# Evacuation and row normalisation moved from VectorE to ScalarE in a four-stream kernel, with a new order of its steps

## The chip, the core and the metric

The kernel runs on 1 core of one Trainium2 chip. The metric is the device time of one execution in microseconds (us). The engines are called PE (TensorE), DVE (VectorE), ACT (ScalarE), POOL (GpSimd) and SP (SyncE). Each works through its own list of instructions in order and waits on semaphores for the others.

## What is computed

64 sequences of 64 tokens and 256 channels pass through four layers:

- Layer 0: each sequence takes one of three small MLPs with a residual, chosen by an index, and is normalised by rows.
- Layer 1 (stream A below): `hd = gelu(x @ down_W.T + down_b)`, `he = hd @ expert_W[e].T + ...` with an expert of each sequence, `x = x + he @ up_W.T + up_b`, then a row normalisation with gamma and beta.
- Layer 2 (streams A, B and D): a second row normalisation scaled and shifted by an embedding of the timestep (`xm`), attention with 16 heads of 16 channels (`q`, `k`, `v`, a bias of 64x64 for each head, a mask), the output layer `x3 = xm + ctx @ Wo + bo`, a row normalisation, and a feed-forward part of 256 to 1024 to 256 channels with its residual.
- Layer 3 (stream C): a row normalisation, one over the tokens of a sequence, a softmax router that picks 2 of 8 experts for each token, and the experts' MLPs (256 to 1024 to 256), whose outputs are added to `x`.

A row normalisation is `(x - mean) / sqrt(var + 1e-5)` over the 256 channels of a token. Since the probabilities of attention sum to 1, adding the bias `bv` to each v row adds `bv` to each context row, and so `bv @ Wo` to each row of the output layer.

## The kernel before

It has three parts. The first (0 to some 250 us) is layer 0. The second (to some 1150 us) is layers 1 and 2 and the router. The third (to the end) loops over 71 tiles of 128 tokens for the experts of layer 3. The change is in the second part.

The second part works on 8 groups of 8 sequences (512 tokens). Four streams of work run one behind the other: in round i, stream A (layer 1, q, k, v) works on group i, B (attention, output layer, its normalisation) on group i-1, D (feed-forward) on group i-2 and C (layer 3's front and the router) on group i-3. There are 11 rounds. Rounds 3 to 7 hold all four streams; rounds 4 to 7 are a loop. What engines do in a round is cut into steps with names such as `A.r1`, and the list `ORDER` (line 58) is the order of the steps for every engine: each engine walks through `ORDER` and executes its own share of each step. So `ORDER` alone decides what is queued behind what.

PE writes into 8 banks of PSUM, four for A and D (`banks_a`) and four for B and C (`banks_b`). `FILLS` (line 64) says for each step which units it fills, in which bank, and which engine reads the unit and thereby frees it. `Units.wait_free` makes PE wait until the bank's earlier unit has been read.

The steps that matter here, with their lines in `kernel.py` before:

- `A.x1`: PE turns the input into columns (L661), ACT evacuates. POOL gathers the experts' weights `wsel` (L2014).
- `A.dn`, `A.ex`, `A.up`: layer 1's three matmuls. ACT does the gelu, DVE the two additions (L1382, L1387).
- `A.r1`: PE turns the result back into rows, units r10 and r11 (L652). DVE takes the statistics (L1358, L1361, L1363), POOL the power -0.5 (`rstd`, L2004), DVE normalises from PSUM (L1376), POOL multiplies by gamma and adds beta (L2021, L2023), DVE takes the second statistics from SBUF, POOL the power, DVE normalises again (L1396). All of this is one step.
- `A.x2`: PE turns the rows into columns, DVE computes `xm` and its split into a high and a low part (L1404 to L1414). `A.q`, `A.k`, `A.v0`, `A.v1`: the projections (PE L636, L719, L723). ACT evacuates q, DVE evacuates k with bias and head mask into `kbd` (L1423), and v with its bias row `bvrow` into `vbd` (L1435, L1439).
- `B.s0`, `B.s1`: scores (PE L739). DVE adds the bias to them and takes the maxima (L1448, L1454, L1456), POOL subtracts (L2038). `B.e0`, `B.e1`: the exponential on ACT. `B.m0`, `B.m1`: sums on DVE (L1461), the product on POOL (L2045). `B.t0`, `B.t1`: transposes (PE L751), `B.p0`, `B.p1`: context (PE L768), `B.o`: output layer (DVE L1473). `A.bias`, `B.bias`: POOL adds the mask to the loaded bias (L2031).
- `B.r2`: rows again (units r20, r21), statistics and normalisation like the first of `A.r1`. `D.r3` does the same behind the feed-forward part, with a copy of the rows to `xres` (L1493) between.
- `D.h3`: ACT evacuates the columns twice, DVE takes the difference `dlow` (L1481). `D.f1a` to `D.f1d`: the first layer, 12 matmuls each (PE L636) with two gelus on ACT. `D.f2a`, `D.f2b`: the second layer (PE L799).
- `C.h4`, `C.tok`, `C.hf`: normalisation over tokens (DVE L1502 to L1522, POOL L2051). `C.lg`: router (PE L815). `C.ge`, `C.ct`, `C.b2`, `C.hr`, `C.rk`: gates, biases, rows and ranks. `C.scat`: POOL scatters the rows to DRAM in 8 DMAs (L2058).

## Time and profile before

| | |
|---|---|
| median of 3 runs | 1668.42 us (1665.39 to 1669.65) |
| the profiled execution | 1670.17 us, of which the span of its instructions is 1668.4 us |
| busy over the span | PE 1308.4 us, DVE 1007.3, ACT 540.3, POOL 674.7 |
| first expert tile's first matmul | 1172.12 us |
| share of ACT that loads tables | 62 loads of 1283 ns |

The span counts from the first to the last instruction of the profiled execution. A busy time is the time in which an engine executes something; the rest of the span it waits. Where a row ends in brackets, the engine had been idle for that long before the row, and the instruction named had released it. PE's granted clock is given as a share of full speed.

### The profile page before, as it was taken

Reading aid. Unit: us, or ns where it says so; the run is one execution under the profiler, and the core shown is the slowest. Engines: PE = TensorE matmul, PEld = TensorE weight load, DVE = VectorE, ACT = ScalarE, POOL = GpSimd, SP = SyncE. Lnnn points to the kernel's source line nnn. Section 1 sums busy time; section 2 is a strip of 40 time slices with the busy share of each in tenths; the row PEclk is TensorE's granted clock in tenths of the full one; section 3 lists DMA queues with packets and bytes.
Section 4 is the critical chain, followed back from the end, with each engine's and each line's share of the span. In section 5 each row is a group of like instructions: output and inputs, shape, how many; then the busy total and the mean of one; then the engine's idle time right before and its main releaser. Section 6 shows DMA issues by size and latency. Waiting matters only on the chain.

```text
span 1668.4 us, 32824 instructions
## 1 busy us (share of the span) xinstructions
PE 1308.4 (78%) x9934; PEld 1093.2 (66%) x9935; DVE 1007.3 (60%) x2297; ACT 540.3 (32%) x1121; POOL 674.7 (40%) x677
## 2 busy tenths in 40 slices
PE   3787852547878878797797868752999999999994
PEld 3787751435555655655565455531999999999994
...
GB/s 184 62 48 41 49 38 76 39 26 39 26 39 39 26 39 41 60 38 63 38 25 25 38 26 13 240 26 71 208 196 205 193 192 197 207 191 193 201 202 143
DMA packets 152200, 158.65 MB, mean 95 GB/s; under 512 B 81226, under 2 KB 131016, under 8 KB 152072
## 3 DMA queue, kind: packets, MB, share of 16 engines
...
## 4 chain that ended last, share of the span: by engine, by line
PE 54%; DVE 16%; issue 7%; POOL 6%; ACT 2%; DMA 1%; SPq 1%; POOLq 0%; DVEq 0%; ACTq 0%
PE banks_b L1065 12%; PE banks_a L636 8%; PE banks_a L1052 8%; PE banks_b L1052 7%; PE banks_a L799 6%; PE banks_a L719 3%; PE banks_b L739 2%; PE banks_b L815 2%; POOL t_rstd L2051 1%; DVE dlow L1481 1%; POOL rows_in L2058 1%; DVE more L1519 1%; PE banks_b L751 1%; POOL sc L2045 1%; PE banks_a L1040 1%
## 5 line engine op out<-in xcount | busy, mean ns | idle before, releaser
L1065 PE MATMUL banks_b<-w2high,hid_h 128*128 x568 | 166.2, 293 | 0.0
L1940 DVE COPY xsT<-banks_a 128x256 f32<-128x256 f32 x71 | 30.2, 425 | 221.1 <-PE banks_a L1040 221.1
L1065 PE MATMUL banks_b<-w2high,hid_l 128*128 x568 | 160.4, 282 | 0.0
L1065 PE MATMUL banks_b<-w2low,hid_h 128*128 x568 | 160.3, 282 | 0.0
L799 PE MATMUL banks_a<-late,wff 128*128 128x512 f32 x256 | 125.3, 652 | 21.4 <-DVE early L1376 21.4
L1100 ACT ACTIVATE hid<-banks_a,b1c 128x128 f32<-128x128 f32 x288 | 82.4, 369 | 181.5 <-PE banks_a L1052 181.5
L1052 PE MATMUL banks_a<-xsT,w1slot 128*128 128x128 f32 x1152 | 136.3, 277 | 3.8 <-DMA w1slot<-L_cond_exp_w 3.8
L2038 POOL TENSOR_TENSOR sc<-sc,smx 128x1024 f32<-128x1024 f32 x32 | 63.3, 1998 | 182.4 <-DVE smx L1454 182.4
L1052 PEld LDWEIGHTS banks_a<-xsT,w1slot 128*128 128x128 f32 x1152 | 133.6, 194 | 4.2 <-issue 4.2
L2160 POOL DMA_INDIRECT sums<-ys,idxc x71 | 111.1, 1564 | 56.2 <-POOL idxc L2157 51.5
L1052 PE MATMUL banks_b<-xsT,w1slot 128*128 128x128 f32 x1120 | 130.8, 275 | 0.0
L1100 ACT ACTIVATE hid<-banks_b,b1c 128x128 f32<-128x128 f32 x280 | 80.2, 369 | 150.0 <-PE banks_b L1052 150.0
L1052 PEld LDWEIGHTS banks_b<-xsT,w1slot 128*128 128x128 f32 x1120 | 128.2, 192 | 0.0
L2157 POOL CAST idxc<-sc 128x1 uint32 (+1 forms) x71 | 13.3, 187 | 275.9 <-DVE ys L1962 273.6
L1100 ACT ACTIVATE late<-banks_a,colv 128x512 f32<-128x512 f32 x80 | 56.4, 706 | 185.2 <-PE banks_a L636 97.2
L799 PEld LDWEIGHTS banks_a<-late,wff 128*128 128x128 f32 x256 | 53.1, 211 | 88.0 <-issue 75.6
L1065 PEld LDWEIGHTS banks_b<-w2low,hid_h 128*128 128x128 f32 x568 | 108.5, 191 | 0.0
L1065 PEld LDWEIGHTS banks_b<-w2high,hid_h 128*128 128x128 f32 x568 | 108.3, 191 | 0.0
L1065 PEld LDWEIGHTS banks_b<-w2high,hid_l 128*128 128x128 f32 x568 | 108.3, 191 | 0.0
L1954 DVE TENSOR_TENSOR hid_l<-hid,hid_h 128x512 fp32r<-128x512 f32 x142 | 91.4, 685 | 0.0
L1100 ACT ACT_TABLE_LOAD x62 | 79.5, 1283 | 17.9 <-PE banks_a L948 12.3
L2058 POOL DMA_INDIRECT rows_in<-hrow,idx x64 | 67.5, 1054 | 32.6 <-issue 18.0
...
## 6 DMA issues: line engine op xcount, KB each, us to landing
...
w2raw<-L_cond_exp_w SPq DMA_DIRECT2D x8, 1024.0 KB, 13.2
...
```

Of the source, the lines that this page charges most:

```text
L636: last = mm(o, a, b, start=(k == 0), stop=(k == len(pairs) - 1))
L719: last = mm(o, xmT[:, k, b * S:(b + 2) * S], wv[:, k, :], start=(k == 0), stop=(k == 1))
L739: last = mm(PB[b * S:(b + 1) * S, r, pr * D + c * P:pr * D + (c + 1) * P], qT[rows, c, g * S:(g + 1) * S], kbd[rows, c, g, :, :].rearrange ...
L799: last = mm(ua.bank(f"g{c}"), wf2[:, k, ck(c)], fT[:, k, :], start=(k == 0), stop=(k == FC - 1))
L815: last = mm(ub.bank("lg")[:, n * NE:(n + 1) * NE], hfT[:, k, n * P:(n + 1) * P], wrt[:, k, :], start=(k == 0), stop=(k == 1))
L1052: last = mm(bank8(2 + 2 * k + h)[:, ck(f % 4)], w1slot[k][:, c, ck(f)], xsT[:, k, ck(c)], start=(c == 0), stop=(c == 1))
L1065: last = mm(bank8(6 + k)[:, 0:D], h[:, k, f, :], w[:, bass.ds(e * FC + f, 1), :].rearrange("p a n -> p (a n)"), start=(f + n == 0), stop=( ...
L1100: return nc.scalar.activation(out, src, func, **kw)
L1954: tt(hid_l[:, k, at, :], hid[:, k, at, :], hid_h[:, k, at, :].bitcast(F32), ALU.subtract)\
L2038: g.tensor_tensor(sc[:, pr, :, :], sc[:, pr, :, :], wide, ALU.subtract)\
L2058: g.indirect_dma_start(out=rows_in, out_offset=bass.IndirectOffsetOnAxis(ap=idx[:, n, k:k + 1], axis=0), in_=hrow[:, n, k, :], in_offset=N ...
L2160: g.indirect_dma_start(out=sums, out_offset=bass.IndirectOffsetOnAxis(ap=idxc[:, k:k + 1], axis=0), in_=ys[:, k, :], in_offset=None, compu ...
```

## The change

- k and v are evacuated by ACT instead of DVE: `a_k` and `a_v` go from the DVE block to the ACT block. For k, ACT multiplies by the head mask as scale and adds `bkh`, the bias times the mask, computed once. For v it only copies.
- v's bias is not added any more. `bo4 = bv @ Wo + bo` is computed once before the rounds (4 small matmuls on PE, one addition on DVE) and takes the place of `bo` in `B.o`. `bvrow` and its load go; `L2_cond_bv` joins the vectors loaded at the start.
- The three normalisations from PSUM go to ACT, as `out = rs * x + nm` with `nm = -mean * rs`. DVE computes `-mean` (one small instruction more in each), POOL multiplies it by `rs` (one more, behind a wait for its own power), and ACT does the four instructions in new steps `A.n1`, `B.n3`, `D.n4`. `D.n4` copies `xres` on ACT too.
- The second statistics and the second normalisation of A, both on DVE, become steps `A.s2` and `A.n2`. POOL's gamma and beta move to `A.n1`.
- `ORDER` is a new list. `READ_AT` tells `Units.read` that r10 to r31 are now read at the step of the normalisation, so that the counts match.

```diff
-ORDER = ["B.s0", "D.h3", "C.h4", "A.x1", "C.tok", "B.e0", "B.m0", "D.f1a", "D.f1b", "B.bias", "A.dn", "C.hf",
-         "B.t0", "A.ex", "C.lg", "B.s1", "C.ge", "A.up", "D.f1c", "B.e1", "C.ct", "B.p0", "B.m1", "C.b2", "A.r1",
-         "D.f1d", "C.rk", "D.f2a", "D.f2b", "A.bias", "B.t1", "D.r3", "B.p1", "C.hr", "B.o", "A.x2", "B.r2",
-         "A.q", "A.k", "C.scat", "A.v0", "A.v1"]
+ORDER = ["A.x1", "B.s0", "D.h3", "A.dn", "C.h4", "A.ex", "B.e0", "C.tok", "B.m0", "D.f1a", "B.bias", "D.f1b",
+         "D.f1c", "D.f1d", "C.hf", "A.up", "B.t0", "A.r1", "A.n1", "C.lg", "B.s1", "C.ge", "B.e1", "D.f2a",
+         "B.p0", "A.s2", "C.ct", "B.m1", "D.f2b", "C.b2", "B.t1", "D.r3", "A.n2", "B.p1", "B.o", "D.n4", "A.x2",
+         "C.hr", "B.r2", "C.rk", "A.q", "B.n3", "A.bias", "A.k", "A.v0", "C.scat", "A.v1"]
...
-         "A.up": [("u0", "dve", 2), ("u1", "dve", 3)], "A.r1": [("r10", "dve", 0), ("r11", "dve", 1)],
+         "A.up": [("u0", "dve", 2), ("u1", "dve", 3)], "A.r1": [("r10", "act", 0), ("r11", "act", 1)],
...
-         "A.k": [("k0", "dve", 2), ("k1", "dve", 3)], "A.v0": [("v0", "dve", 0), ("v1", "dve", 1)],
-         "A.v1": [("v2", "dve", 2), ("v3", "dve", 3)],
-         "B.o": [("o0", "dve", 1), ("o1", "dve", 2)], "B.r2": [("r20", "dve", 3), ("r21", "dve", 0)],
+         "A.k": [("k0", "act", 2), ("k1", "act", 3)], "A.v0": [("v0", "act", 0), ("v1", "act", 1)],
+         "A.v1": [("v2", "act", 2), ("v3", "act", 3)],
+         "B.o": [("o0", "dve", 1), ("o1", "dve", 2)], "B.r2": [("r20", "act", 3), ("r21", "act", 0)],
...
+READ_AT = {"A.r1": "A.n1", "B.r2": "B.n3", "D.r3": "D.n4"}
...
             def a_ex(i):
-                pe.wait_ge(sem("wsel_ready"), i + 1)
                 ua.wait_free(pe, i, "ex")
                 wait_apart(pe, *ua.read(i, "dn"))
+                wait_apart(pe, sem("wsel_ready"), i + 1)
...
+            def normalise(i, u, units, s, tag, out, lag=0):
+                act.wait_ge(sem(f"{tag}_rstd"), 2 * i + 2)
+                for n in range(TT):
+                    src = u.bank(units[n // 2])[:, (n % 2) * D:(n % 2 + 1) * D]
+                    last = acts(out[:, n, :], src, ACT.Identity, bias=nm[s][:, n:n + 1], scale=rs[s][:, n:n + 1])
+                    if n % 2:
+                        u.done(last, units[n // 2])
...
+            def d_n4(i):
+                act.wait_ge(*ua.filled(i + 2, "r31"))
+                if not (isinstance(i, int) and i == 0):
+                    act.wait_ge(sem("x_stored"), 16 * i)
+                act.wait_ge(sem("l4_rstd"), 2 * i + 2)
+                for k in range(2):
+                    last = acts(xres[:, 2 * k:2 * k + 2, :], ua.bank(f"r3{k}").rearrange("p (a d) -> p a d", a=2), ACT.Copy)
+                last.then_inc(sem("xres_ready"), 1)
+                normalise(i, ua, ["r30", "r31"], "D", "l4", n4row)
...
+            def a_k(i):
+                for c in range(2):
+                    act.wait_ge(*ua.filled(i, f"k{c}"))
+                    src = by_seq(ua.bank(f"k{c}"))
+                    for j in range(2):
+                        last = acts(kbd[:, c, :, j, :], src, ACT.Identity, bias=bkh[:, c, j:j + 1], scale=head_half[:, j:j + 1])
+                    ua.done(last, f"k{c}")
...
+                        if b1 < GB:
+                            last = acts(vbd[rows, b0:b1 + 1:2, :, j * HD:(j + 1) * HD], src, ACT.Copy)
...
+                if tag != "l2":
+                    ts(nm[s][:, :], mv[s][:, :, 0], -1.0, None, ALU.mult)
                 ts(ve[s][:, :], mv[s][:, :, 1], eps, None, ALU.add).then_inc(sem(f"{tag}_var"), 1)
...
             def a_r1(i):
-                normalise(i, ua, ["r10", "r11"], "A", "l1", nrow, EPS)
-
+                stats_of(i, ua, ["r10", "r11"], "A", "l1", EPS)
+
+            def a_s2(i):
                 v.wait_ge(sem("x2_ready"), i + 1)
                 stats(i, "A", [x2row[:, n, :] for n in range(TT)], "l2", EPS)
+
+            def a_n2(i):
                 v.wait_ge(sem("l2_rstd"), i + 1)
...
-                    ub.done(stt(x3T[:, c, :], ub.bank(f"o{c}"), col("L2_cond_bo", c), xmT[:, c, :], ALU.add, ALU.add), f"o{c}")
+                    ub.done(stt(x3T[:, c, :], ub.bank(f"o{c}"), bo4[:, c:c + 1], xmT[:, c, :], ALU.add, ALU.add), f"o{c}")
...
             def rstd(s, i, tag):
                 g.wait_ge(sem(f"{tag}_var"), i + 1)
                 g.tensor_tensor(rs[s][:, :], ve[s][:, :], mhalf[:, 0:TT], ALU.pow).then_inc(sem(f"{tag}_rstd"), 1)
+                if tag != "l2":
+                    wait_apart(g, sem(f"{tag}_rstd"), 2 * i + 1)
+                    g.tensor_tensor(nm[s][:, :], nm[s][:, :], rs[s][:, :], ALU.mult).then_inc(sem(f"{tag}_rstd"), 1)
```

How the new list moves instructions, at three places of the loop's round. A row has the line, the operation, what it writes from what, and the semaphores it waits for.

**PE, from the first layer of the feed-forward part to the second.** L636 and L644 are the matmuls: from `dhigh` and `whigh` for `D.f1a` to `D.f1d`, from `upT` for `A.up`. L652 and L660 are the transposes of `A.r1`, L815 and L823 `C.lg`, L739 and L747 `B.s1`, L799 and L807 `D.f2a`. Before:

```order
L815 MATMUL banks_b<-wrt,more 128x8 [waits b_read_by_act]
L739 MATMUL banks_b<-early 64x128 [waits b_read_by_act]
L636 MATMUL banks_a<-early,upT 128x512 [waits a_read_by_act]
L636 MATMUL banks_a<-dhigh,whigh 128x512 [waits a_read_by_act,h3_split]
L838 MATMUL banks_b<-ident,cmix 8x128 [waits b_read_by_dve,cmix_ready]
L652 MATMUL banks_a<-ident,early 128x128 [waits a_read_by_act]
L799 MATMUL banks_a<-late,wff 128x512 [waits a_read_by_dve]
```

Now:

```order
L644 MATMUL banks_a<-early,upT 128x512 [waits a_read_by_act]
L759 MATMUL banks_b<-ident,sc 128x128 [waits b_read_by_dve,probs_ready]
L660 MATMUL banks_a<-ident,early 128x128 [waits a_read_by_act]
L823 MATMUL banks_b<-wrt,more 128x8 [waits b_read_by_act]
L747 MATMUL banks_b<-early 64x128 [waits b_read_by_act]
L807 MATMUL banks_a<-late,wff 128x512 [waits a_read_by_act]
L776 MATMUL banks_b<-pT,early 32x64 [waits b_read_by_dve]
```

All of `D.f1a` to `D.f1d` now stand ahead of `A.up`. Behind `C.lg` and `B.s1` the second layer follows at once, and its first bank waits for ACT's `A.n1` instead of DVE.

**DVE, from the statistics of `A.r1` on.** L1376 and L1396 are the two normalisations. Before:

```order
L1363 TENSOR_SCALAR ve_A<-mv_A 128x4 [waits l1_step]
L1376 TENSOR_SCALAR early<-banks_a,mv_A,rs_A 128x256 [waits l1_rstd]
L1358 BN_STATS st_A<-early 128x6 [waits x2_ready]
L1361 BN_AGGR mv_A<-st_A 128x2 [waits l2_step]
L1363 TENSOR_SCALAR ve_A<-mv_A 128x4 [waits l2_step]
L1396 TENSOR_SCALAR early<-early,mv_A,rs_A 128x256 [waits l2_rstd]
```

Now:

```order
L1427 TENSOR_SCALAR nm_A<-mv_A 128x4 [waits l1_step]
L1428 TENSOR_SCALAR ve_A<-mv_A 128x4
L1559 COPY lgs<-banks_b 128x32 [waits b_filled]
L1486 TENSOR_TENSOR sc<-banks_b,early 128x4x2x128 [waits b_filled]
L1524 SCALAR_TENSOR_TENSOR more<-banks_a,colv,more 128x512 [waits a_filled]
L1421 BN_STATS st_A<-early 128x6 [waits x2_ready]
```

The first statistics, the second ones and the second normalisation (L1459, now behind `D.r3`'s statistics) stand apart, with `C.lg`, `B.s1`, `C.ge` and `D.f2a` between the first two.

**POOL, at the end of the round.** L2031 and L2071 add the mask, L2058 and L2098 are the scatter. Before:

```order
L2004 TENSOR_TENSOR rs_A<-ve_A,mhalf 128x4 [waits l2_var]
L2031 TENSOR_TENSOR early<-early,mspace 128x1024
L2004 TENSOR_TENSOR rs_D<-ve_D,mhalf 128x4 [waits l4_var]
L2004 TENSOR_TENSOR rs_B<-ve_B,mhalf 128x4 [waits l3_var]
L2058 DMA rows_in<-hrow,idx 33792x258 [waits idx_ready,b_read_by_act]
```

Now:

```order
L2043 TENSOR_TENSOR nm_D<-nm_D,rs_D 128x4 [waits l4_rstd]
L2040 TENSOR_TENSOR rs_B<-ve_B,mhalf 128x4 [waits l3_var]
L2043 TENSOR_TENSOR nm_B<-nm_B,rs_B 128x4 [waits l3_rstd]
L2071 TENSOR_TENSOR early<-early,mspace 128x1024
L2098 DMA rows_in<-hrow,idx 33792x258 [waits idx_ready,b_read_by_act]
```

`A.bias` went from beside the second normalisation of A to behind `B.r2`; the scatter and then the next round's `wsel` (now ahead of `B.s0`) follow it.

## Rows read from the trace of the kernel before

**Rows 1.** Busy by stretch: start:end, length, PE PEld DVE ACT POOL, clock, DMA share, GB/s.
```profile
382.90:466.50 83.60, 67.50 (x508) 45.06 (x508) 56.71 (x105) 25.70 (x32) 34.60 (x26) 0.89 0.20 32
...
760.60:859.60 99.00, 81.09 (x567) 55.77 (x567) 76.77 (x173) 31.73 (x41) 45.37 (x35) 0.83 0.22 42
...
958.60:1055.20 96.60, 73.29 (x519) 52.27 (x519) 64.31 (x148) 28.80 (x37) 34.96 (x24) 0.82 0.10 35
...
1046.00:1166.00 120.00, 59.75 (x226) 40.85 (x224) 64.25 (x201) 34.76 (x39) 47.60 (x32) 0.66 0.35 115
```

**Rows 2.** Timeline of PE, one loop round: start, length, what, [idle before <-releaser].
```profile
760.57 1.22 PE L636 MATMUL banks_a<-thigh,whigh 128*128 128x512 f32 x2 [3.56 <-DVE tlow L1414]
...
775.95 1.42 PE L739 MATMUL banks_b<-early 32*64 32x128 f32 x64
...
785.86 0.72 PE L636 MATMUL banks_a<-dhigh,whigh 128*128 128x512 f32 x2 [4.07 <-DVE dlow L1481]
...
802.52 3.58 PE L815 MATMUL banks_b<-wrt,more 128*128 128x8 f32 x16 [4.49 <-DVE more L1522]
...
806.46 2.34 PE L739 MATMUL banks_b<-early 32*64 32x128 f32 x64 [0.36 <-DVE lgs L1527]
...
817.64 0.60 PE L838 MATMUL banks_b<-ident,cmix 128*8 128x128 f32 x4
...
821.55 1.09 PE L652 MATMUL banks_a<-ident,early 128*128 128x128 f32 x8
...
829.31 16.55 PE L799 MATMUL banks_a<-late,wff 128*128 128x512 f32 x32 [3.56 <-DVE early L1376]
...
847.44 1.04 PE L652 MATMUL banks_a<-ident,more 128*128 128x128 f32 x8
...
853.84 1.04 PE L661 MATMUL banks_a<-ident,early 128*128 128x128 f32 x8
```

**Rows 3.** Timeline of DVE, the same round.
```profile
777.41 2.36 DVE L1448 TENSOR_TENSOR sc<-banks_b,early 128x1024 f32<-128x1024 f32 x2 [0.40 <-PE banks_b L739]
...
781.93 3.80 DVE L1481 TENSOR_TENSOR dlow<-late,dhigh 128x512 fp32r<-128x512 f32 x2
...
785.65 2.11 DVE L1502 BATCH_NORM_STATS2 st<-more 128x6 f32<-128x64 f32 x16
...
802.30 1.28 DVE L1468 COPY pT<-banks_b 128x512 f32<-128x512 f32 x2
...
817.52 1.41 DVE L1387 SCALAR_TENSOR_TENSOR early<-banks_a,colv,early 128x512 f32<-128x512 f32 x2
...
838.33 4.99 DVE L1396 TENSOR_SCALAR early<-early,mv_A,rs_A 128x256 f32<-128x256 f32 x4 [1.13 <-POOL rs_A L2004]
```

**Rows 4.** Timeline of POOL, the same round.
```profile
780.98 4.20 POOL L2038 TENSOR_TENSOR sc<-sc,smx 128x1024 f32<-128x1024 f32 x2 [7.27 <-DVE smx L1454]
...
838.26 4.26 POOL L2031 TENSOR_TENSOR early<-early,mspace 128x1024 f32<-128x1024 f32 x2
...
850.34 1.02 POOL L2004 TENSOR_TENSOR rs_D<-ve_D,mhalf 128x4 f32<-128x4 f32 x1 [7.82 <-DVE ve_D L1363]
```

**Rows 5.** Groups of POOL over five rounds: xcount | busy, mean ns | idle before.
```profile
L2058 POOL DMA_INDIRECT rows_in<-hrow,idx x32 | 31.3, 978 | 9.2 <-issue 9.2
...
L2014 POOL COPY wsel<-expT 64x64 f32 x40 | 10.4, 286 | 5.3 <-issue 5.2
```

**Rows 6.** Timeline of ACT: a q unit, a plain copy, two normalisations of the first part.
```profile
763.53 0.69 ACT L1100 ACTIVATE early<-banks_a,bq 128x512 f32<-128x512 f32 x1 [10.35 <-PE banks_a L636]
...
31.90 0.38 ACT L1100 ACTIVATE r_ins<-banks_a 128x256 f32<-128x256 f32 x1 [3.01 <-PE banks_a L974]
...
244.97 1.09 ACT L1100 ACTIVATE xmT<-r_outs,rnb,rrs 128x256 f32<-128x256 f32 x2 [6.01 <-DVE rnb L1823]
```

**Rows 7.** Timeline of PE, round 1 (streams A and B alone).
```profile
368.24 1.93 PE L768 MATMUL banks_b<-pT,early 128*32 128x64 f32 x64 [15.29 <-DVE pT L1468]
```

**Rows 8.** Line 1396 on DVE over the span: ns min/median/max.
```profile
L1396 DVE TENSOR_SCALAR early<-early,mv_A,rs_A x32: 399/1304/2215, 293.2 to 941.9; 128x256 f32<-128x256 f32 x32
```

More of the change, by code:

```diff
@@ L137, in wait_free @@
                 before = max(here)
-                who = self.units[before[1]][1]
-                last[who] = max(last.get(who, before), before)
-        for back, j in last.values():
+                _, who, _, _, at = self.units[before[1]]
+                last[who] = max(last.get(who, (-99, 0, 0)), (before[0], at, before[1]))
+        for back, _, j in last.values():
             pe.wait_ge(*self.read(i + back if back else i, self.units[j][0]))
@@ L223, in build @@
         b2e = sb("b2e", [NE, D])
-        g1row, be1row, bvrow = (sb(n, [P, D]) for n in ("g1row", "be1row", "bvrow"))
+        g1row, be1row = (sb(n, [P, D]) for n in ("g1row", "be1row"))
+        bo4 = sb("bo4", [P, DC])
+        bkh = sb("bkh", [P, DC, 2])
         mspace = sb("mspace", [P, B // 2 * S // 2])
@@ L1016, in _ @@
             r_down(NR - 1, 1)
+            pe.wait_ge(sem("setup_read"), 8)
+            pe.wait_ge(sem("l2_loaded"), 16 * len(W_L2))
+            for c in range(DC):
+                for k in range(2):
+                    last = mm(PS[:, c:c + 1], wo[:, k, ck(c)], col("L2_cond_bv", k), start=(k == 0), stop=(k == 1))
+            last.then_inc(sem("setup_filled"), 1)
             pe.wait_ge(sem("ry_ready"), NR)
@@ L1125, in a_q, with a_v @@
                     ua.done(acts(qT[:, c, :], ua.bank(f"q{c}"), ACT.Identity, bias=bq4[:, c:c + 1], scale=HD ** -0.5), f"q{c}")
+            def a_k(i):
[5 more added lines that the diff above has]
+                    ua.done(last, f"k{c}")
+            def a_v(i, units):
+                if isinstance(i, int) and i == 0 and units[0] == 0:
+                    act.wait_ge(sem("vbd_cleared"), 1)
+                for n in units:
+                    act.wait_ge(*ua.filled(i, f"v{n}"))
+                    for j in range(2):
+                        rows = slice(j * S, (j + 1) * S)
+                        src = ua.bank(f"v{n}")[rows, :].rearrange("p (b a j d) -> p b a j d", b=2, j=2, d=HD)[:, :, :, j, :]
+                        b0, b1 = (b + j for b in v_seqs(n))
+                        if b1 < GB:
+                            last = acts(vbd[rows, b0:b1 + 1:2, :, j * HD:(j + 1) * HD], src, ACT.Copy)
+                        else:
+                            for h, b in enumerate((b0, 0)):
+                                last = acts(vbd[rows, b, :, j * HD:(j + 1) * HD], src[:, h], ACT.Copy)
+                    ua.done(last, f"v{n}")
             def b_e(i, duo):
@@ L1370, in wait @@
                         v.wait_ge(*u.filled(i + lag if lag else i, units[n // 2]))
-                stats(i, s, srcs, tag, eps, wait)
-                if before:
-                    before()
-                v.wait_ge(sem(f"{tag}_rstd"), i + 1)
-                for n in range(TT):
-                    last = ts(out[:, n, :], srcs[n], mv[s][:, n, 0:1], rs[s][:, n:n + 1], ALU.subtract, ALU.mult)
-                    if n % 2:
-                        u.done(last, units[n // 2])
+                stats(i, s, halves(u, units), tag, eps, wait)
             def a_ex(i):
@@ L1488, in d_r3 @@
             def d_r3(i):
-                def keep():
-                    if not (isinstance(i, int) and i == 0):
-                        wait_apart(v, sem("x_stored"), 16 * i)
-                    for k in range(2):
-                        last = cp(xres[:, 2 * k:2 * k + 2, :], ua.bank(f"r3{k}").rearrange("p (a d) -> p a d", a=2))
-                    last.then_inc(sem("xres_ready"), 1)
-                normalise(i, ua, ["r30", "r31"], "D", "l4", n4row, EPS, keep, 2)
+                stats_of(i, ua, ["r30", "r31"], "D", "l4", EPS, 2)
             def c_tok(i):
@@ L1659, in setup_cols @@
                 v.wait_ge(sem("setup_read"), 1)
+                for c in range(DC):
+                    ts(bkh[:, c, :], head_half[:, :], col("L2_cond_bk", c), None, ALU.mult)
                 ts(bq4[:, :], colv[:, ROW["L2_cond_bq"]:ROW["L2_cond_bq"] + 2], HD ** -0.5, None, ALU.mult)\
```

69 lines of the change are left out of this document (30 added, 39 removed), and 2 rows, old and new, of the table VECS.

## The prediction

> **What bounds the kernel now.** I first read the busy time by stretch [rows 1]. In a loop round of 99.0 us PE is busy for 81.1 us and DVE for 76.8, POOL for 45 and ACT for 32. No engine is full, so the round is set by waits; but PE and DVE are both near enough to it that each wait of one for the other counts, and ACT has two thirds of its time free. Five full rounds lie between 466.5 and 958.6 us, 98.4 us each on average; round 2 has 83.6, the round behind the loop 96.6. Then I followed PE's timeline through one round [rows 2], since PE is the fullest. It idles four times for long, each time for DVE: 3.56 us before q (760.57) for `tlow`, 4.07 before `D.f1a` (785.86) for `dlow`, 4.49 before `C.lg` (802.52) for `C.hf`, 3.56 before `D.f2a` (829.31) for the normalisation of `A.r1`. A gap also costs behind itself: B.s1 takes 2.34 us at 806.46 where B.s0 took 1.42 at 775.95, so PE ran at its lower level. Last I read DVE and POOL over the same time [rows 3, 4]: `dlow` took 3.80 us while POOL subtracted (780.98), and the second normalisation 4.99 us for four instructions while POOL added the mask (838.26), where one such instruction takes 399 ns at best [rows 8].
>
> **The new round, in four pieces.** I walk the chain that ends last, with the durations of the rows; every hand-over that a row includes stays in.
>
> 1. From q to `D.f1a`: 25.3 us before (760.57 to 785.86) [rows 2]. q, k and v take PE 15.4 us, to 775.95. Now `A.x1` comes next. Its transposes are 1.0 us, and their bank waits for ACT's last v copies: 0.8 us. B.s0 is 1.4, DVE's share of it 4.5 (777.41 to 781.93), `dlow` 3.8 [rows 3], hand-overs 0.3. Sum 27.2. ACT's list here is q, `B.n3`, k, v: 1.4 + 2.1 + 2.8 + some 4 us in 15, so it keeps up but for the 0.8. `A.dn` and `A.ex` lie under DVE's work.
> 2. From `D.f1a` to `D.f2a`: 43.5 us before. Now the chain is DVE's own. `A.ex` 0.7, then `C.tok`, `B.m0` and `C.hf` as now, 16.6 us (785.65 to 802.30), `A.up` 1.4 (817.52) [rows 3], then PE's transposes of `A.r1` 1.1, `C.lg` 3.6, `B.s1` 2.3 [rows 2], hand-overs 0.4. Sum 26.1. The four steps `D.f1a` to `D.f1d`, some 11 us of PE, now run beside DVE's 16.6 instead of in front of PE's next work. `A.n1` is ready in time: the statistics of `A.r1` and POOL's power run beside `C.lg`. This is where the gain is, 17.4 us.
> 3. From `D.f2a` to `D.r3`: 18.1 us before (829.31 to 847.44). Now `B.p0`, `C.ct` and `C.b2`, 3.9 us (817.64 to 821.55), stand in it too [rows 2]. Sum 22.0.
> 4. From `D.r3` to q: 12.1 us before (847.44 to 859.58). Transposes and statistics 2.9, to POOL's 850.34, power 1.1 [rows 4], the new product 0.6, xres on ACT 1.4 (two of 0.69), four normalisations 2.1 [rows 6], the transposes of `A.x2` 0.6 for the half that waits, then DVE's `xm`: it took 4.7 us from the end of the transposes (853.84 + 1.04) to q at 859.6, and 4.5 with the first half done earlier. Sum 13.2. `A.n2` is not in this chain, if its four instructions take 1.6 us (399 ns each) now that `A.bias` no longer runs beside them.
>
> Sum: 27.2 + 26.1 + 22.0 + 13.2 = 88.5 us against 98.4, 9.9 less; five rounds give 50 us.
>
> **Prices that the trace does not show.** POOL's product of 128x4: between nothing, if it hides behind ACT, and the power's 1.02 [rows 4]; I take 0.6, since it is an easier operation behind one more wait. ACT's normalisation of 128x256: 0.38 as a plain copy to 0.69 as a whole 128x512 unit [rows 6]; I take 0.52, near the 1.09 for two with bias and scale tiles. k and v on ACT write scattered pieces: 0.38 to 0.69 each again, v 0.45. With all at the upper ends a round is 0.4 + 0.7 + 1.5 = 2.6 us longer, with all at the lower 1.5 shorter. DVE gets some 13 us of work less and three instructions of 0.1 us more; of this only what lay in the chain counts, and it is in the sum. The loads of ACT's tables fall from 7 to 4 in a round; they lie in idle time, so nothing. The setup of `bo4` and `bkh` and one more small load cost under 1 us once; the first expert tile does not wait for them.
>
> **The other rounds.** Round 1 lacks D and C. PE waits 15.29 us there at 368.24 [rows 7] for a copy that stands behind A's second normalisation on DVE; the new list puts `B.t1` ahead of `A.n2`. But POOL's gamma and beta, some 5 us, now stand ahead of the subtraction of `B.s1`: 10 us less. Round 2, without C, gains little for the same reason: 3 less. The round behind the loop is like a loop round without A: 9 less. The first A alone: the second normalisation without POOL beside it, 4.99 to 1.6, minus the product: 2.8 less. The last two rounds: two normalisations with product and xres in line, 2 more.
>
> Sum of all: 50 + 10 + 3 + 9 + 2.8 - 2 = 73 us. The profiled execution had 1670.2 us, so 1597 us at today's PE speeds.
>
> **The clock.** In the round the granted clock is 0.83 [rows 1], and q, which follows 3.56 us of idling, runs at the lower level of 1.2 GHz first: two matmuls begin 1.0 us apart (1.22 us for the first two at 760.57). In the new list PE has transposes of `C.hr`, `B.r2` and `C.rk` right ahead of q, the gap before `D.f1a` shrinks from 4.07 to some 2 us, and the one before `C.lg` goes mostly. If q runs at 2.4 GHz throughout, piece 1 loses 2.3 us; if `C.lg` and B.s1 do too, piece 2 loses 2. I take about a third of that, 10 us over seven rounds: 1587. This profiled execution lies 1.75 us above the median of the runs, so I say **1586 us** for the median, 82 us or 4.9% less.
>
> The Trainium skill, "TensorE: Matmul & The Clock Gate", Part 1, says that the slow level is the default and activity releases it; by it alone all of a denser round would be fast, and the time some 20 us lower than mine. The rows agree in direction (0.89 in round 2 with 67.5 us busy of 83.6, 0.66 in the thin stretch from 1046), but 0.83 stands at 81.1 of 99.0 busy, so short gaps cost out of proportion; I keep a third. The skill's "SBUF — State Buffer", section on the two separate sides, says that DVE and POOL share a port pair that one instruction locks whole. By it `A.n2` is cheap only while POOL has no large instruction beside it, and if POOL were late enough for its mask to meet `A.n2` again the sum would be 3.4 us a round higher. The 4.99 us beside 4.26 of POOL agree.
>
> **Rivals.**
>
> - *All at full speed.* The gaps close as walked and PE stays at 2.4 GHz in q, `C.lg` and B.s1: 4.3 us less a round than my walk, 1597 - 7 x 4.3 = 1567. This is what the rule of the clock gate in the Trainium skill, named above, would give. For it: round 2's 0.89. Against: the wait for `A.up` before `A.r1` remains, about 2.4 us.
> - *ACT becomes the engine that others queue for.* Its list now holds waits for POOL's product (`A.n1`, `D.n4`, `B.n3`) ahead of the exponentials, gelus and copies that PE needs, and POOL's list at the round's end is power, mask, scatter, `wsel`: 1.6 + 4.3 for the mask, 10 for eight scatters and 3 for `wsel` (busy and idle of both groups divided by their rounds) [rows 4, 5] before B.s0's subtraction, 19 us in all from some 2 us behind q on, where PE and DVE reach that point 22 us behind q. With 3 to 6 us more a round half of the gain goes: 1610 to 1635. For it: ACT goes from 32 to 43 us of busy time with tighter order. Against: 45 us stay free.
> - *The same time.* The chain is only shifted, DVE's 16.6 us pieces meet POOL elsewhere, and each gap reopens: 1668.
> - *Slower, by the clock.* The small gaps left (2.4 us before `A.r1`, the one before `D.f1a`, bank waits on ACT) are enough to drop PE to its lower level in most of the round. PE's work is 81.1 x 0.83 = 67 us at full speed, and some 7 us of gaps stay. The round gets longer than 98.4 when 67 / c + 7 > 98.4, that is at a clock c under 0.73. At 0.66 as after 1046 [rows 1] it is 108.5: five rounds give +50, the others +15, 1733. Against: PE is denser in the new round, and the thin stretch idles half of the time.
>
> **How the numbers follow.** Forecast (some gain of the clock, walk right within its bounds) 0.60; all at full speed 0.17; ACT or POOL in the way 0.15; same 0.03; slower by the clock 0.05. A measurement of this kernel can tell 0.3%, 5 us, from no change. So faster 0.92, same 0.03, slower 0.05. The range holds the forecast with its bounds (2.6 x 7 = 18 us up, 1.5 x 7 = 10 down) and most of the two cases beside it: 1560 to 1624.
>
> **What the profile should show.** A loop round of 85 to 89 us. `D.f1a` to `D.f1d` in one run beside DVE's `C.tok` to `C.hf`; PE's wait before `C.lg` under 1 us; `D.f2a` within 1 us of the end of B.s1; `A.n2` at 1.6 us. ACT 42 to 45 us busy a round, DVE 58 to 63. A clock over 0.83. My forecast is wrong if PE waits for ACT before `A.x1`, `D.f2a` or `A.x2` by more than 2 us each, if POOL's scatter or `wsel` ends last before B.s0's subtraction or `A.ex`, or if the clock falls.

## The result, and the profile after

The changed kernel takes 1554.87 us (median of 4 runs, 1554.01 to 1556.62) against 1669.04 for the kernel before (4 runs on the same chip): the ratio is 0.9319, with a 95% interval of 0.9300 to 0.9338. The forecast was 1586, with a range from 1560 to 1624: the direction holds and so does the walk through the round; the term for the clock does not (see below). The time lies 5 us below the range, and the gain is 114 us where 82 were forecast. The profiled execution took 1555.19 us, its span is 1553.5.

Busy time by stretch of the changed kernel (columns as in [rows 1]): round 2, one loop round, all five loop rounds (the five rounds 3 to 7, which have every step in them), the round behind the loop, and the last two rounds.

```profile
368.50:447.10 78.60, 66.78 (x509) 45.08 (x509) 39.52 (x81) 36.98 (x58) 34.83 (x29) 0.91 0.18 35
...
779.90:862.50 82.60, 72.03 (x570) 49.88 (x567) 61.98 (x149) 40.48 (x65) 45.66 (x38) 0.94 0.20 45
...
447.10:862.50 415.40, 366.12 (x2831) 252.54 (x2831) 310.03 (x734) 202.49 (x325) 220.37 (x182) 0.92 0.21 47
862.50:942.60 80.10, 64.36 (x520) 45.41 (x519) 52.34 (x131) 35.96 (x60) 39.54 (x29) 0.89 0.17 57
942.60:983.60 41.00, 34.74 (x155) 23.87 (x155) 16.96 (x82) 15.43 (x24) 10.72 (x10) 0.96 0.51 174
983.60:1055.60 72.00, 14.05 (x62) 10.47 (x63) 41.33 (x99) 19.84 (x19) 32.73 (x21) 0.50 0.24 75
```

The kernel before in the loop and in its last two rounds:

```profile
466.50:958.60 492.10, 403.94 (x2831) 278.00 (x2831) 384.34 (x861) 158.63 (x205) 219.13 (x167) 0.84 0.22 40
...
1055.15:1107.47 52.32, 43.45 (x154) 29.35 (x155) 20.18 (x87) 14.47 (x21) 11.71 (x11) 0.79 0.49 161
1107.47:1172.12 64.65, 14.07 (x63) 10.49 (x63) 38.11 (x99) 19.50 (x16) 33.36 (x20) 0.50 0.24 82
```

A loop round is 83.1 us on average (415.4 / 5) and was 98.4. PE runs the same matmuls (2831 records in both) in 366 us where it needed 404: the granted clock rose from 0.84 to 0.92. DVE lost 74 us and ACT gained 44 over the five. In the round shown below PE is idle for 10.6 of 82.6 us; in the walked one it was idle for 17.9 of 99.0. ACT also loads its tables less often, four times a round instead of seven (39 times in the whole kernel instead of 62), because its gelus and exponentials no longer alternate. The last round is the one that got longer, by 7.4 us.

PE through one loop round, columns as in [rows 2]:

```profile
779.92 0.73 PE L644 MATMUL banks_a<-thigh,whigh 128*128 128x512 f32 x2
...
793.66 0.66 PE L669 MATMUL banks_a<-ident,early 128*128 128x128 f32 x4 [0.35 <-ACT early L1114]
794.24 1.43 PE L747 MATMUL banks_b<-early 32*64 32x128 f32 x64
...
804.17 1.22 PE L644 MATMUL banks_a<-dhigh,whigh 128*128 128x512 f32 x2 [1.49 <-DVE dlow L1519]
...
822.87 1.09 PE L660 MATMUL banks_a<-ident,early 128*128 128x128 f32 x8 [1.44 <-DVE early L1447]
823.79 1.85 PE L823 MATMUL banks_b<-wrt,more 128*128 128x8 f32 x16
826.32 2.35 PE L747 MATMUL banks_b<-early 32*64 32x128 f32 x64 [0.67 <-DVE lgs L1559]
828.65 7.56 PE L807 MATMUL banks_a<-late,wff 128*128 128x512 f32 x16
...
839.15 0.60 PE L846 MATMUL banks_b<-ident,cmix 128*8 128x128 f32 x4 [1.91 <-DVE cmix L1590]
...
850.28 1.04 PE L660 MATMUL banks_a<-ident,more 128*128 128x128 f32 x8
...
861.08 1.09 PE L660 MATMUL banks_b<-ident,more 128*128 128x128 f32 x8 [1.72 <-ACT hrow L1114]
```

Of the four long waits of [rows 2] three are gone (q, `C.lg`, `D.f2a`), and the one before `D.f1a` is 1.49 us. The first two matmuls of q took 1.22 us and take 0.73; `C.lg` took 3.58 and takes 1.85: both now run at 2.4 GHz. `C.lg` does so in all five loop rounds, q in four; in the first of them, behind a gap of 2.99 us, q's first two still take 1.11 us. The four steps of `D.f1` stand in one run from 804.17 to 817.5, beside DVE's `C.tok` to `C.hf`. The new instructions, on DVE (A.n2), ACT (n3, two of v, xres) and POOL (the product):

```profile
853.08 1.38 DVE L1459 TENSOR_SCALAR early<-early,mv_A,rs_A 128x256 f32<-128x256 f32 x4
```
```profile
783.56 1.93 ACT L1114 ACTIVATE more<-banks_b,nm_B,rs_B 128x256 f32<-128x256 f32 x4
...
788.01 0.78 ACT L1114 ACTIVATE early<-banks_a 64x256 f32<-64x256 f32 x2
...
854.87 1.09 ACT L1114 ACTIVATE xres<-banks_a 128x512 f32<-128x512 f32 x2 [1.86 <-POOL nm_D L2043]
```
```profile
827.34 0.20 POOL L2043 TENSOR_TENSOR nm_A<-nm_A,rs_A 128x4 f32<-128x4 f32 x1
```

### The profile page after: what moved, and what is told of

Same layout as the page of the kernel before. It is cut to its first block, busy times and chain, and to the rows that moved or that the text cites. A ratio compares the mean times of both kernels' runs of the same rounds, so it can differ in the third digit from the quotient of the medians.

```text
span 1553.5 us, 32910 instructions
## 1 busy us (share of the span) xinstructions
PE 1252.9 (81%) x9942; PEld 1058.0 (68%) x9943; DVE 891.5 (57%) x2108; ACT 611.2 (39%) x1314; POOL 673.9 (43%) x702
## 4 chain that ended last, share of the span: by engine, by line
PE 52%; DVE 16%; issue 6%; POOL 6%; ACT 4%; DMA 1%; SPq 1%; DVEq 0%; POOLq 0%; ACTq 0%
PE banks_b L1079 13%; PE banks_a L1066 8%; PE banks_b L1066 8%; PE banks_a L644 6%; PE banks_a L807 4%; PE banks_a L727 3%; POOL t_rstd L2091 1%; DVE more L1551 1%; PE banks_b L747 1%; DVE t_mul L1547 1%; POOL sc L2085 1%; DVE dlow L1519 1%; DVE st_A L1421 1%; PE banks_a L669 1%; POOL rows_in L2098 1%
## 5 line engine op out<-in xcount | busy, mean ns | idle before, releaser
L807 PE MATMUL banks_a<-late,wff 128*128 128x512 f32 x256 | 121.8, 631 | 3.8 <-ACT early L1114 3.8
L1486 DVE TENSOR_TENSOR sc<-banks_b,early 128x1024 f32<-128x1024 f32 x32 | 37.7, 1219 | 113.7 <-PE banks_b L747 113.5
L807 PEld LDWEIGHTS banks_a<-late,wff 128*128 128x128 f32 x256 | 50.9, 205 | 65.0 <-issue 58.8
L2098 POOL DMA_INDIRECT rows_in<-hrow,idx x64 | 67.4, 1054 | 46.9 <-DVE idx L1607 23.2
## 6 DMA issues: line engine op xcount, KB each, us to landing
w2raw<-L_cond_exp_w SPq DMA_DIRECT2D x8, 1024.0 KB, 12.7
```

What stands on the lines that cost most here:

```text
L807: last = mm(ua.bank(f"g{c}"), wf2[:, k, ck(c)], fT[:, k, :], start=(k == 0), stop=(k == FC - 1))
L1486: last = tt(nat(sc[:, pr, :, :]), PB[:, :, pr * D:(pr + 1) * D].rearrange("p r (c x) -> p r c x", c=2), nat(bias[:, duo, pr, :, :]), ALU.add)
L2098: g.indirect_dma_start(out=rows_in, out_offset=bass.IndirectOffsetOnAxis(ap=idx[:, n, k:k + 1], axis=0), in_=hrow[:, n, k, :], in_offset=N ...
```

## The experiments

"Round" is the mean of the five loop rounds, from the starts of q in each trace. Each ratio is to the kernel before, run on the same chip beside it. A difference in us between two of the kernels is one between runs on different chips, on which the kernel before had medians of 1666.8 to 1670.7; up to 4 us of such a difference can be the chip's.

| kernel | median us | ratio, 95% interval | round us |
|---|---|---|---|
| after | 1554.87 | 0.9319, 0.9300 to 0.9338 | 83.1 |
| e1_old_order | 1736.64 | 1.0417, 1.0392 to 1.0442 | 107.6 |
| e9_old_order_unblocked | 1663.06 | 0.9987, 0.9959 to 1.0016 | 97.1 |
| e2_new_order_dve | 1600.46 | 0.9591, 0.9569 to 0.9612 | 92.2 |
| e4_norm_dve | 1600.47 | 0.9588, 0.9561 to 0.9616 | 92.2 |
| e3_kv_dve | 1556.18 | 0.9334, 0.9308 to 0.9359 | 83.1 |
| e12_f1_back | 1665.86 | 0.9984, 0.9968 to 1.0000 | 99.0 |
| e13_f1_back_ahead | 1595.42 | 0.9553, 0.9527 to 0.9579 | 88.7 |
| e11_bias_back | 1556.51 | 0.9337, 0.9310 to 0.9365 | 83.1 |
| e5_fill_before | 1647.61 | 0.9884, 0.9866 to 0.9901 | 94.6 |
| e6_fill_after | 1574.01 | 0.9442, 0.9426 to 0.9458 | 85.2 |
| e8_tail | 1543.40 | 0.9258, 0.9242 to 0.9273 | 83.1 |
| e10_tail_and_m1 | 1557.72 | 0.9343, 0.9317 to 0.9368 | 85.4 |

**Order against evacuation.** Three kernels, each the changed one but for a part.

```
 e1: ORDER of the kernel before, with
     "A.r1", "A.n1", "A.s2", "A.n2", "D.f1d", ...   "D.r3", "D.n4", "B.p1", "C.hr", ...   "B.r2", "B.n3", "A.q"
 e2: - ("r10", "act", 0) ... ("k0", "act", 2) ... ("v0", "act", 0) ...
     + ("r10", "dve", 0) ... ("k0", "dve", 2) ... ("v0", "dve", 0) ...   (steps n1, n3, n4, k, v on DVE; no product)
 e4: the same for r1, r2, r3 alone
```

> The evacuation moved to ACT as in the change, but every step in the order of the kernel before: A.n1, A.s2 and A.n2 right behind A.r1, D.n4 behind D.r3, B.n3 behind B.r2. Theory (the order brings the gain, ACT only lightens DVE's queue, and the normalisations are in line there as before): a loop round of 94 to 97 us against 98.4 before and 83.1 after, total 1640 to 1660. Rival (the evacuation brings it, DVE is the engine that is short): a round under 89 us, total under 1600, granted clock near 0.92 in it. The second normalisation should take 5 us again, since POOL's mask stands beside it again.

> The new order with its separate steps, but k, v, the three normalisations and the copy into xres on DVE, without POOL's product; v's bias stays folded. Theory (the order brings the gain): DVE has some 13 us more in a round of 83, of which k, v and B.n3 fall into its 12.55 us of idling behind q; what is in line is A.n1 (2.1 us) in piece 3 and D.n4 for ACT's. A round of 85 to 88 us, total 1570 to 1595. Rival (the evacuation brings it): a round over 93 us, total over 1630.

> The changed kernel with the normalisations and the copy into xres back on DVE, k and v on ACT, POOL's product gone. Theory: D.n4 and xres stand in line on DVE ahead of A.x2 (3.4 us against ACT's 3.0 and product 0.4) and A.n1 ahead of B.s1's sums, so 1 to 4 us more a round: total 1562 to 1585. Rival (nothing, because one product less pays for it): within 5 us of 1555.

e2 came out 68 us faster than before: the order alone, with all the work still on DVE. That is above my range by 5 us, and e4 is above its range by 15. The evacuation alone, in e1, is 68 us *slower* than before, which no forecast had. PE, ACT and POOL of e1 in one round:

```profile
863.67 16.14 PE L807 MATMUL banks_a<-late,wff 128*128 128x512 f32 x32 [4.73 <-ACT late L1114]
889.29 6.68 PE L644 MATMUL banks_b<-early,wat 128*128 128x512 f32 x8 [4.81 <-ACT early L1114]
```
```profile
859.61 1.93 ACT L1114 ACTIVATE early<-banks_a,nm_A,rs_A 128x256 f32<-128x256 f32 x4 [6.41 <-POOL nm_A L2043]
...
885.76 1.08 ACT L1114 ACTIVATE xres<-banks_a 128x512 f32<-128x512 f32 x2 [3.58 <-POOL nm_D L2043]
```

`D.f2a` waits for the last gelu of `D.f1d`. The matmuls of `D.f1d` end at 858.6, but its gelus stand in ACT's queue behind `A.n1`, which waits 6.41 us for POOL, takes 1.93 itself and is followed by a table load of 1.28; the last gelus start at 862.85. `B.o` waits 4.81 us in the same way for a copy that stands behind `D.n4`. The Trainium skill says in "PSUM — Partial Sum Buffer", Engine vs sequencer instructions, that ScalarE's queue is strictly first in, first out; the trace agrees. So I moved the waiting steps behind the ready ones, in the old order; the order on PE, DVE and POOL stays as in e1:

```
- "A.r1", "A.n1", "A.s2", "A.n2", "D.f1d", "C.rk", ...   "D.r3", "D.n4", "B.p1", "C.hr", "B.o"
+ "A.r1", "D.f1d", "A.n1", "A.s2", "A.n2", "C.rk", ...   "D.r3", "B.p1", "C.hr", "D.n4", "B.o"
```

> The old order with the evacuation on ACT as in e1_old_order, but A.n1 (with A.s2 and A.n2) behind D.f1d and D.n4 behind B.p1 and C.hr, so that PE's waits for a gelu and for the context copy (4.73 and 4.81 us in a round of e1_old_order) are not behind ACT's waits for POOL. Theory (ACT's queue in order is what made e1_old_order slower): 7 to 10 us a round come back, a round of 97 to 100 us, total 1655 to 1685. Rival (the old order with ACT is slow for another reason, POOL's product or longer hand-overs): over 1715.

73.6 us come back, and the result is the time of the kernel before. In the old order the evacuation on ACT is thus worth nothing when its waits are well placed, and costs 68 us when they are not; in the new order it is worth 45.6 (e2 against after). The 68 us of the order by itself are not taken apart in full: below, two steps of `D.f1` are worth 40.5 and `A.bias` nothing; the other moves were not tested one by one. What e4 loses shows on PE:

```profile
776.34 2.34 PE L747 MATMUL banks_b<-early 32*64 32x128 f32 x64 [3.64 <-DVE lgs L1555]
...
812.35 0.63 PE L669 MATMUL banks_a<-ident,early 128*128 128x128 f32 x4 [3.03 <-DVE more L1430]
```

`B.s1` waits 3.64 us where it waited 0.67, since DVE normalises `A.n1` (1.90 us, and a wait of 1.13 for POOL) before it copies the logits; `A.x2` waits 3.03 us behind xres and `D.n4`. The granted clock of its loop is 0.88.

**k and v.** e3 puts only `A.k`, `A.v0` and `A.v1` back on DVE.

> The changed kernel with k and v alone back on DVE. Theory: they lie in DVE's idle 12.55 us behind q, beside PE's q, k and v; a round within 1 us of 83.1, total 1552 to 1562. Rival (DVE is short, or its writes beside POOL's scatter and mask cost): 2 us or more a round, over 1565.

It holds: 1.3 us more, inside the spread of the runs. The 45.6 us are those of the normalisations and xres; k and v fall into DVE's 12.55 us of idling behind q.

**D.f1 beside DVE's chain.** This takes step 2 of the working by itself.

```
-  "D.f1a", "B.bias", "D.f1b", "D.f1c", "D.f1d", "C.hf", ... "B.s1", "C.ge", "B.e1", "D.f2a"
+  "D.f1a", "B.bias", "D.f1b", "C.hf", ... "B.s1", "C.ge", "D.f1c", "B.e1", "D.f1d", "D.f2a"     (e12)
+  "D.f1a", "B.bias", "D.f1b", "C.hf", ... "B.s1", "D.f1c", "D.f1d", "C.ge", "B.e1", "D.f2a"     (e13)
```

> The changed kernel with D.f1c and D.f1d alone back behind B.s1 (D.f1c behind C.ge, D.f1d behind B.e1). Theory (step 2 of the prediction: PE's D.f1 beside DVE's 16.6 us is where the gain is): 5.4 us of matmuls stand in line again in front of D.f2a, and PE idles ahead of C.lg, so C.lg, B.s1 and D.f1c begin at 1.2 GHz: 5 to 8 us a round in seven rounds, total 1590 to 1612. Rival (PE has the time anyway): under 1570.

e12 loses the whole gain, 111 us, two to three times what I gave it (35 to 57). PE and ACT show why:

```profile
796.49 1.97 PE L660 MATMUL banks_a<-ident,early 128*128 128x128 f32 x8 [6.87 <-DVE early L1447]
...
818.91 9.43 PE L807 MATMUL banks_a<-late,wff 128*128 128x512 f32 x16 [7.86 <-ACT late L1114]
```
```profile
813.87 1.06 ACT L1114 ACTIVATE sc<-sc 128x1024 f32<-128x1024 f32 x1 [3.50 <-POOL sc L2078]
```

The 6.87 us are the price that I meant. The 7.86 are ACT's queue again: I had put `D.f1d` behind `B.e1`, whose exponentials wait for POOL. With this order gelus and exponentials alternate on ACT again, seven table loads a round instead of four, and one of them (1.28 us) lies inside the wait of 7.86.

> As e12_f1_back, but D.f1c and D.f1d stand right behind B.s1 and ahead of C.ge and B.e1, so that ACT's gelus of them are not queued behind exponentials that wait for POOL (PE waited 7.86 us ahead of D.f2a for them). Theory: what stays is the plain price of D.f1c and D.f1d in line: 5.4 us of matmuls at 2.4 GHz, and the clock lost in C.lg, B.s1 and the first of them: a round of 89 to 92 us against 83.1, total 1595 to 1620. Rival (the wait behind ACT's queue was all of e12_f1_back's loss): a round under 85 us, total under 1570. Other rival (the order of ACT's queue had nothing to do with it): total over 1645.

It comes out at the lower edge, with 6.71 us of waiting ahead of `A.r1`, `C.lg` back at 3.42 us, and no wait ahead of `D.f2a`:

```profile
752.93 1.96 PE L660 MATMUL banks_a<-ident,early 128*128 128x128 f32 x8 [6.71 <-DVE early L1447]
754.69 3.42 PE L823 MATMUL banks_b<-wrt,more 128*128 128x8 f32 x16
767.53 7.03 PE L807 MATMUL banks_a<-late,wff 128*128 128x512 f32 x16
```

So the place of these two steps on PE is worth 40.5 us. From e12 to e13 only ACT's order differs, with `D.f1c` and `D.f1d` ahead of `C.ge` and `B.e1`, and that is worth 70.4. A round is 10.3 us shorter by it: 7.86 are the wait itself, and 2.4 come from the matmuls behind it, since the same `D.f2a` takes 9.43 us behind the wait and 7.03 without it. A wait ahead of PE is paid twice here.

**The mask.** e11 puts `A.bias` back between `D.f2b` and `B.t1`.

> The changed kernel with A.bias back where it stood, between D.f2b and B.t1. POOL is free there from 847.9, and A.n2 begins at 853.1. Theory (it is the mask beside A.n2 that made it 4.99 us; here the mask is over when A.n2 begins): A.n2 stays at 1.4 us, total 1550 to 1562. Rival (the mask meets A.n2 again, 3.4 us a round in line over seven rounds): over 1572.

It holds; A.n2 keeps its median of 407 ns an instruction. In the loop the new place of `A.bias` brings nothing; A.n2 is cheap because it was moved itself: in e1, where both stand at their old places, its four instructions take 4.99 us again.

**The clock.** e5 moves nothing and only gives PE something to do in its gaps.

```
+            def keep_busy(u, i, name, n):
+                u.wait_free(pe, i, name)
+                for _ in range(n):
+                    mm(u.bank(name)[:, 0:P], ident[:, :], ident[:, :], start=True, stop=True)
```

> The kernel before, with matmuls of the identity by itself put where PE waits longest, into the bank that is filled next: 12 ahead of q, 14 ahead of D.f1a, 15 ahead of C.lg, 12 ahead of D.f2a. Nothing is moved; they only keep PE at work. Theory (a gap costs a second time through the clock): q, C.lg, B.s1 and the first matmuls of D.f1 and D.f2 run at 2.4 GHz; what lies in line of that is q's 2.3 us, C.lg's and B.s1's 2.6 and some 1 to 2 of D.f1 and D.f2: a round of 91 to 95 us against 98.4, total 1620 to 1650. Rival (the clock is no part of the gain, the round is set by DVE): within 5 us of 1669.

It holds: 3.9 us a round, 19 us in all. The loop's granted clock is 0.93 instead of 0.84, q's first two matmuls take 0.73 us and `C.lg` 1.98, with every step where it was. One of the four gaps was not filled:

```profile
784.95 1.98 PE L827 MATMUL banks_b<-wrt,more 128*128 128x8 f32 x16 [0.95 <-DVE more L1534]
...
809.57 4.56 PE L671 MATMUL banks_a<-ident 128*128 128x128 f32 x24 [2.97 <-DVE early L1388]
...
813.92 13.96 PE L810 MATMUL banks_a<-late,wff 128*128 128x512 f32 x32
```

The fillers ahead of `D.f2a` write to the bank that DVE's `A.n1` frees. So PE waits for it first (2.97 us here) and the fillers then stand in line, and `D.f2a` starts only at 813.92. `D.f2` is faster behind them (13.96 us where it took 16.4), but in this place the fillers cost about 2 us more than they bring. So 3.9 us a round is a lower bound for what the clock is worth in the old order. The order alone does not fix the clock either: one of the 13 runs of the kernel before on this chip took 1645.64 us at a granted clock of 0.886 over its span, where the others had 0.863 to 0.869 and 1663.8 to 1668.8 us; why is not known.

> The changed kernel with such matmuls in the gaps that it has left: 10 ahead of A.ex, 9 ahead of D.f1a, 9 ahead of A.r1, 12 ahead of C.ct. Theory: D.f1a and D.f1b (804 to 809 us at 1.05 us for two) come to 0.62, but run beside DVE's chain, so of the 2.3 us only what B.s1 and D.f2a lose shows, some 1 us a round: total 1540 to 1552. Rival (the fillers delay what is late): over 1556.

This failed, and the rival holds. D.f1a does start at 2.4 GHz (0.70 us for two), and the loop's clock is 0.96, but DVE's chain to `C.hf` is as long as before, so nothing comes of it. The 2.1 us a round are lost behind `B.s1`, where `D.f2a` runs at a lower clock (granted 0.77 over it):

```profile
838.03 9.15 PE L817 MATMUL banks_a<-late,wff 128*128 128x512 f32 x16
```

It takes 9.15 us for 7.56 in the changed kernel, 1.6 of the 2.1. The twelve fillers ahead of `C.ct` (24 records, 2.94 us) outlast the 1.91 us that they were to fill and cost 0.8. A higher clock is only worth something in line.

**The end of the router.** Why the last round became longer, on PE, DVE and POOL of the changed kernel:

```profile
1012.50 3.58 PE L823 MATMUL banks_b<-wrt,more 128*128 128x8 f32 x16 [26.85 <-DVE more L1554]
```
```profile
1000.57 8.92 DVE L1547 TENSOR_TENSOR t_mul<-t_rstd,sty 128x16 f32<-128x16 f32 x1 [8.88 <-POOL t_rstd L2091]
```
```profile
985.73 1.04 POOL L2098 DMA_INDIRECT rows_in<-hrow,idx  x1 [5.26 <-ACT hrow L1114]
...
997.60 2.94 POOL L2091 TENSOR_TENSOR t_rstd<-t_var,mhalf 128x16 f32<-128x16 f32 x1
1000.52 8.94 POOL L2181 TENSOR_TENSOR w2low<-w2raw,w2high 128x2048 fp32r<-128x2048 f32 x2
```

The same place of the kernel before, where the round begins at 1107.47:

```profile
1122.94 3.58 PE L815 MATMUL banks_b<-wrt,more 128*128 128x8 f32 x16 [13.52 <-DVE more L1522]
```
```profile
1127.76 1.72 DVE L1534 TENSOR_TENSOR gd<-mx 128x4 f32<-128x4 f32 x1
1129.51 4.42 DVE L1536 CAST mif<-mi 128x8 f32<-128x8 uint32 x1
```
```profile
1116.79 2.93 POOL L2051 TENSOR_TENSOR t_rstd<-t_var,mhalf 128x16 f32<-128x16 f32 x1
...
1122.90 11.00 POOL L2140 TENSOR_TENSOR w2low<-w2raw,w2high 128x2048 fp32r<-128x2048 f32 x2 [3.18 <-ACT w2high L1100]
```

In both kernels POOL's eight scatters stand ahead of the power. But `C.hr` now stands behind `D.n4` on ACT, so the first scatter begins 2.2 us behind the round's first transposes, where it came 1.8 us ahead of them (1105.65), and the power starts 14.0 us into the round instead of 9.3: 4.7 us. Then the subtraction, which waited for ACT before, follows the power at once, and DVE's product of 128x16 takes 8.92 us beside it instead of 0.18: 8.7 us. Together they are the longer wait ahead of `C.lg`, 26.85 for 13.52. About 5.8 us come back behind it: before, the subtraction met `gd` and `mif` (1.72 and 4.42 us) instead, and PE waited 11.75 us ahead of `cmix` where it now waits 5.93. That leaves 7.4. e8 moves both the scatters and the subtraction, so it shows what the two cost together:

```
  rounds(steps, NG, "BDC")
+ last_scat = steps.pop("C.scat")
  rounds(steps, NG + 1, "DC")
...
- rounds(steps, NG + 2, "C", {"C.tok": low2})
+ rounds(steps, NG + 2, "C", {"C.tok": lambda: last_scat(NG - 2)})
+ last_scat(NG - 1)
+ low2()
```

> The changed kernel with another order on POOL alone behind the loop: in the last round the power of C.tok stands ahead of the eight scatters of the round before it, and the two large subtractions for w2low stand behind the last scatters. Theory: PE's 26.85 us ahead of C.lg are 8 us of scatters ahead of the power (989.4 to 997.6) and 8.8 us in which DVE's t_mul (8.92 us for 128x16) stands still beside POOL's subtraction (8.94 us): both go, total 1537 to 1543. Rival (the w2 preparation or the scatters end last anyway): within 4 us of 1555.

It holds but for 0.4 us: the wait of 26.85 us is now 11.73, the last round 59.9 us instead of 72.1. Of the 15.1 us gained there 2.9 are given back, since DVE must wait 3.21 us for the later scatters before it writes `hrow` again. **e8 is the fastest kernel of this study, 11.5 us below the changed one.**

```profile
998.83 3.58 PE L823 MATMUL banks_b<-wrt,more 128*128 128x8 f32 x16 [11.73 <-DVE more L1554]
```

> e8_tail with one place of the order changed besides: D.f2a, B.m1, A.s2, D.f2b, B.p0, C.ct, C.b2, B.t1 for D.f2a, B.p0, A.s2, C.ct, B.m1, D.f2b, C.b2, B.t1. PE's 1.91 us ahead of C.ct go, since D.f2b stands in front of it, and DVE sums the second half of the scores (842.4) before the statistics of A.s2, so that POOL's product and B.t1 come some 3 us earlier. Theory (PE's row from D.f2a to B.t1 is in line): 0.5 to 1.5 us a round less, total 1532 to 1540. Rival (q waits for DVE's tlow, which comes no earlier): 1543 plus or minus 3.

This failed by 18 us. The wait ahead of `C.ct` goes, as meant, but from `D.f2a` to the end of `D.r3` it is 24.8 us where it was 22.7:

```profile
836.54 15.94 PE L807 MATMUL banks_a<-late,wff 128*128 128x512 f32 x32
...
856.80 3.00 PE L759 MATMUL banks_b<-ident,sc 128*128 128x128 f32 x16
859.59 1.71 PE L660 MATMUL banks_a<-ident,more 128*128 128x128 f32 x8
```

The waits are 1.05 us less (1.91 ahead of `C.ct` is gone, 0.86 for ctT is new). The same matmuls are slower: `D.f2` takes 15.94 us in one run where its two halves took 14.5, `B.t1` 3.00 for 1.97 and `D.r3` 1.71 for 1.04, with a granted clock of 0.60 to 0.63 over these last two. In all five rounds PE's 2831 matmuls take 378 us instead of 366, at 0.90 instead of 0.92: 2.3 us a round, which is the whole loss. Why the clock falls there stays open.

## Why the prediction was right and wrong

By the profiled executions 1670.2 - 1555.2 = 115.0 us were gained, and 82.8 were forecast:

| part | forecast, with its share of the clock | measured |
|---|---|---|
| five loop rounds | -57.1 | -76.7 |
| round 1 | -10 | -12.5 |
| round 2 | -4.4 | -5.0 |
| the round behind the loop | -10.4 | -16.5 |
| the last two rounds | +2 | -11.3 + 7.4 |
| up to the first q | -2.8 | -1.9 |
| expert tiles | 0 | +1.6 |

(I share the 10 us of the clock out as 1.43 to each of the five rounds, round 2 and the one behind the loop.)

**The four pieces.** In the round from 779.92 they are 24.3, 24.5, 21.6 and 12.2 us, 82.5 in all, against 27.2, 26.1, 22.0 and 13.2 walked (88.5; the prediction set this beside the mean of 98.4, but the round that it walked, from 760.57, is 99.0). The largest term, `D.f1` beside DVE's work, was rightly seen: e13 shows what two of its four steps are worth, 5.6 us a round. Piece 1 is 2.7 us short of the walk in q, k and v (12.7 us up to 792.65 where I put 15.4), piece 2 by 1.7 in `C.lg`: that is 4.4 of 6.0 us, and it is the clock. The other 1.6 are hand-overs and prices, most of them small: product 0.20 where I put 0.6, two xres 1.09 for 1.4, four normalisations 1.93 for 2.1, the bank wait ahead of `A.x1` 0.35 for 0.8. Two larger ones cancel in piece 3: `D.f2` takes 14.5 us where 16.4 were walked, again the clock, and a wait of 1.91 us ahead of `C.ct` was not walked.

**The step that failed** is "I take about a third of that". The prediction gave the clock 10 us over seven rounds, 1.4 a round. q (but for the first loop round) and `C.lg` are at 2.4 GHz throughout, not for a third, and are 4.4 us a round shorter than walked; e5 shows that filled gaps bring at least 3.9 us a round even in the old order. Over five rounds this is (4.4 - 1.4) x 5 = 15 us of the 19.6 missed in them. "All at full speed", which I gave 0.17 and 1567, is nearer to what happened in the loop, save that `B.s1` takes 1.89 to 2.35 us; the 12 us by which the result lies below its 1567 came from outside the loop. I had used 0.83 at 81.1 us busy of 99.0 [rows 1] as evidence against it, but this is a mean over a round: what decides is which instruction stands behind the gap, and I had listed those gaps myself and seen them close.

**The last two rounds** were put at +2 for two more instructions in line. I had not walked them. In the first of them, with `D.f1` in one run, the granted clock goes from 0.79 to 0.96 and PE's busy time from 43.45 to 34.74, 8.7 of the 11.3 us; that the one run of `D.f1` is the cause is not shown by a run. In the second the power starts later and the subtraction meets `t_mul`, as told above. The price of moving `C.hr` behind `D.n4` was not looked for in the last round.

**The round behind the loop** gained 16.5 us where 10.4 were forecast. PE's same matmuls take 64.36 us where they took 73.29, at 0.89 instead of 0.82, and the waits ahead of `C.lg` (5.55 us, now 0.81) and of `C.ct` (4.60, now none) went.

**Up to the first q** I forecast 2.8 us for an A.n2 without the mask. With A alone there is nothing between `A.s2` and `A.bias` on POOL, and the four instructions take 4.98 us beside 4.24 of POOL as before. The 1.9 gained come from x rows that arrived 3.5 us earlier, which no part of the change explains.

**The rival "ACT becomes the engine that others queue for"** did not happen in this order, but it is real: two steps of `D.f1` behind exponentials that wait for POOL cost 70 us (e12 against e13), with the lower clock behind the wait and the extra table loads in it; two waits for POOL ahead of ready work cost 73.6 (e1 against e9). In 1610 to 1635 I had priced it too low. My own e12 fell into it.

**The signs named in advance:** ACT 40.5 us busy a round (42 to 45 forecast, so below it), DVE 62.0 (58 to 63), A.n2 1.38 (1.6), `D.f2a` right behind `B.s1`, no wait ahead of `C.lg`, 1.44 ahead of `A.r1` (2.4), clock 0.94 (over 0.83), the round 83.1 (85 to 89, so below it). POOL has no time to spare at one place: `wsel` ends at 799.36, and `B.s0`'s subtraction on POOL starts 0.01 us behind it.
